# Splitting the second expert matrix during the first attention, 71 expert slots, a tile-by-tile second normalisation, and a routing stage with interleaved chains and a three-engine table

## The edit

- `w2` is loaded in two transfers and split in the first attention too. There are now 16 parts for both matrices, four of them behind each of the first four groups of heads; nothing is split at attention's end or in `route`. To make room, attention's buffers lie in `z`, and the rings of the first `attn_post` shrink.
- `experts` runs 71 slots instead of 72.
- `rms_logits` takes mean and root of each tile by itself on POOL, scales a tile 5 steps behind its load (9 before) and reads the logits once at the end.
- `route` interleaves its dependent chains, each operation waiting only for what it needs; the named one-hots of the table are made by ACT (5 of 8) and POOL (3 of 8), and DVE makes the other one-hots only. The expert of each slot is computed before the table is read.

```diff
 def attention(...):
-            PARTS=8
+            PARTS=16
+            split_tiles=[... for raw,high,_ in (first,second) for i in range(8)]
...
                 group(0,first=True)
-                if ahead:
-                    for i in range(PARTS//2): split(i)
+                for turn in range(4 if ahead else 0):
+                    if turn: group(0)
+                    for i in range(4*turn,4*turn+4): split(i)
...
-                    with pool.Fori(1,BATCH*GROUPS):
+                    with pool.Fori(4 if ahead else 1,BATCH*GROUPS):
                         group(0)
                 values(1)
                 if ahead:
-                    for i in range(PARTS//2,PARTS): split(i)
 def attn_post(...):
-        RL=8; ...
-        RY=3; RT=4; ...
+        RL=8 if last else 6; ...
+        RY=3; RT=4 if last else 3; ...
-                for n in range(NT+12):
-                    new,x,k=tiles(n,0,9,12)
+                KEEP=12 if last else 9
+                for n in range(NT+KEEP):
+                    new,x,k=tiles(n,0,7,KEEP)
 def rms_logits(...):
-        GROUPED,SCALED,TURNED,KEPT,OUT=GROUP+2,9,10,13,20
+        SCALED,KEPT=5,8
...
-                for t in range(0,NT,GROUP):
-                    pool.wait_ge(ms_ready,1).then_inc(ms_ready,-1)
-                    nc.gpsimd.tensor_tensor(rstd[:,t:t+GROUP],ms[:,t:t+GROUP],half[:],ALU.pow).then_inc(rstd_ready,1)
+                for t in range(NT):
+                    pool.wait_ge(squares,t+1)
+                    nc.gpsimd.tensor_scalar(ms[:,t:t+1],ss[:,t:t+1],1.0/DIM,RMS_EPS,ALU.mult,ALU.add).then_inc(ms_made,1)
+                    pool.wait_ge(ms_made,t+1)
+                    nc.gpsimd.tensor_tensor(rstd[:,t:t+1],ms[:,t:t+1],half[:],ALU.pow).then_inc(rstd_ready,1)
...
+                for n in range(NT+SCALED):
+                    if n<NT:
                         dve.wait_ge(rows_loaded[n%R],16).then_inc(rows_loaded[n%R],-16)
-                        weighted(0,n)
+                        weighted(0,n); issued+=1; firsts[n]=issued
+                    if n-2 in seconds:
+                        dve.wait_ge(dve_done,seconds[n-2])
+                        dve.sem_inc(rows_free,1); dve.sem_inc(z_ready,1)
+                    if n-1 in firsts:
+                        dve.wait_ge(dve_done,firsts[n-1])
+                        weighted(1,n-1); issued+=1; seconds[n-1]=issued
 def route(...):
-        Q=2*NT; PER_CHUNK=8; SCALED=6; CHUNKS=Q//PER_CHUNK
+        Q=2*NT; PER_CHUNK=8; SCALED=5; CHUNKS=Q//PER_CHUNK
-            if prepare:
-                @block.gpsimd
-                def _(pool):
-                    for i in range(8):
-                        ...
-                        nc.gpsimd.tensor_copy(high[:,at],raw[:,at].bitcast(F32)).then_inc(high_ready,1)
-                        pool.wait_ge(high_ready,1).then_inc(high_ready,-1)
-                        nc.gpsimd.tensor_tensor(raw[:,at],raw[:,at].bitcast(F32),high[:,at].bitcast(F32),ALU.subtract).then_inc(low_done,1)
+            @block.gpsimd
+            def _(pool):
+                for c in range(CHUNKS):
+                    pool.wait_ge(direct_free,1).then_inc(direct_free,-1)
+                    for i in range(SCALED,PER_CHUNK):
+                        nc.gpsimd.tensor_scalar(named[:,c%2,i,:],marks[:,0:SLOTS0],slotf[:,q:q+1],marks[:,128+q:129+q],ALU.is_equal,ALU.mult).then_inc(direct_ready,1)
...
-                def done(i):
-                    i.then_inc(dve_done,1); dve.wait_ge(dve_done,1).then_inc(dve_done,-1)
+                def do(i):
+                    i.then_inc(dve_done,1); issued+=1
+                    return issued
+                def after(count): dve.wait_ge(dve_done,count)
...
+                after(hit); hit=tt(e[:],e[:],key[:],ALU.mult)
+                after(upper); lower=ts(one[:,:,0,:],one[:,:,1,:],-1.0,1.0,ALU.mult,ALU.add)
+                after(hit); top=red(a[:,0],by_tile(e[:]),ALU.max)
+                guarded=ts(sg[:],mg[:],EPS,None,ALU.add)
...
+                for c in range(CHUNKS):
                     dve.wait_ge(hot_free,1).then_inc(hot_free,-1)
-                    V.tensor_tensor(in_slot[...],...); V.tensor_tensor(in_row[...],...)
-                    for i in range(SCALED,PER_CHUNK):
-                        V.tensor_scalar(named[:,c%2,i,:],...)
+                    dve.sem_inc(direct_free,1)
+                    slot_made=do(V.tensor_tensor(in_slot[...],...))
+                    after(row_made)
+                    if c>0: dve.sem_inc(row_ready,1)
+                    row_made=do(V.tensor_tensor(in_row[...],...))
+                    after(slot_made)
                     dve.sem_inc(hot_ready,1)
+                later=tt(ge[:],...); ...; do(V.tensor_copy(eid[:],ef[:]))
                 dve.wait_ge(table_full,1).then_inc(table_full,-1)
...
-                tt(ge[:],...); red(ef[:],...); ts(ef[:],...); done(V.tensor_copy(eid[:],ef[:]))
 def experts(...):
-        U=4
+        U=4; REST=USED%U                                  # USED=SLOTS0-1
```

More of the change, by code:

```diff
@@ L56, in attention @@
         if ahead:
-            w1,w1_d,w1h,w2,w2_d,held,held_d=ahead
-            w_loaded=[sem(f"w_loaded{i}") for i in range(2)]; high_ready=sem("high_ready"); low_done=sem("low_done"); held_loaded=sem("held_loaded")
-            PARTS=8
-            raw_flat,high_flat=(v[:].rearrange("p k n -> p (k n)") for v in (w1,w1h))
+            first,second,held,held_d=ahead
+            w_loaded=[sem(f"w_loaded{i}") for i in range(4)]; high_ready=sem("high_ready"); low_done=sem("low_done"); held_loaded=sem("held_loaded")
+            PARTS=16
+            split_tiles=[(raw[:].rearrange("p k n -> p (k n)")[:,1024*i:1024*i+1024],high[:].rearrange("p k n -> p (k n)")[:,1024*i:1024*i+1024]) for raw,high,_ in (first,second) for i in range(8)]
         S=ps("S",[128,3,2,512]); OP=ps("OP",[128,512]); TP=ps("TP",[128,512])
@@ L137, in _ @@
                 if ahead:
-                    for k in range(KC): sp.dma_start(w1[:,k,:].bitcast(F32),w1_d[128*k:128*k+128,:]).then_inc(w_loaded[k],16)
-                    sp.dma_start(w2[:].bitcast(F32),w2_d.rearrange("(k p) n -> p k n",p=128)).then_inc(held_loaded,16)
+                    for k in range(KC): sp.dma_start(first[0][:,k,:].bitcast(F32),first[2][128*k:128*k+128,:]).then_inc(w_loaded[k],16)
+                    for k in range(2): sp.dma_start(second[0][:,2*k:2*k+2,:].bitcast(F32),second[2][256*k:256*k+256,:].rearrange("(k p) n -> p k n",p=128)).then_inc(w_loaded[2+k],16)
                     for tile,value in zip(held,held_d): sp.dma_start(tile[:],value).then_inc(held_loaded,16)
@@ L871, in _ @@
-                for n in range(NT+OUT-TILES+1):
-                    first,second=n<NT,1<=n<=NT
-                    if first:
-                        dve.wait_ge(rows_loaded[n%R],16).then_inc(rows_loaded[n%R],-16)
-                        weighted(0,n)
[L876 to L887, removed]
+                firsts={}; seconds={}
@@ new lines, in ts, with red @@
+                def ts(o,x,s1,s2,o1,o2=ALU.bypass): return do(V.tensor_scalar(o,x,s1,s2,o1,o2))
+                def red(o,x,op): return do(V.tensor_reduce(o,x,AX.X,op))
+                top=red(a[:,0],by_tile(lm),ALU.max)
+                best=tt(mg[:],lu[:,:,0,:],lu[:,:,1,:],ALU.max)
+                after(top); less=tt(p[:],lm,over(a[:,0],GR),ALU.subtract)
+                after(best)
+                for i in range(PER): below=tt(d[:,:,i,:],lu[:,:,i,:],mg[:],ALU.subtract)
+                after(less); dve.sem_inc(p_ready,1)
@@ new lines, in _ @@
+                do(V.memset(zero[:],0.0)); do(V.tensor_copy(tri[:],trif[:])); made=do(V.memset(zeros[:],0.0))
+                after(below); dve.sem_inc(d_ready,1)
+                after(made)
+                dve.wait_ge(e_ready,1).then_inc(e_ready,-1)
+                total=red(a[:,1],by_tile(e[:]),ALU.add)
+                dve.wait_ge(pu_ready,1).then_inc(pu_ready,-1)
+                both=tt(sg[:],pu[:,:,0,:],pu[:,:,1,:],ALU.add)
+                after(total); inverse=do(V.reciprocal(whole[:],a[:,1]))
@@ new lines, in _ @@
+                after(both); both=do(V.reciprocal(sg[:],sg[:]))
+                after(inverse); groups=tt(p[:],e[:],over(whole[:],GR),ALU.mult)
+                after(both); tt(pu[:,:,0,:],pu[:,:,0,:],sg[:],ALU.mult)
+                scaled=tt(pu[:,:,1,:],pu[:,:,1,:],sg[:],ALU.mult)
+                after(groups); first=red(v[:,0],by_tile(p[:]),ALU.max)
+                after(scaled); best=tt(mg[:],pu[:,:,0,:],pu[:,:,1,:],ALU.max)
+                after(first); hit=tt(e[:],p[:],over(v[:,0],GR),ALU.is_equal)
@@ new lines, in _ @@
+                upper=tt(one[:,:,1,:],pu[:,:,1,:],pu[:,:,0,:],ALU.is_gt)
+                after(hit); hit=tt(e[:],e[:],key[:],ALU.mult)
+                after(upper); lower=ts(one[:,:,0,:],one[:,:,1,:],-1.0,1.0,ALU.mult,ALU.add)
+                after(hit); top=red(a[:,0],by_tile(e[:]),ALU.max)
+                guarded=ts(sg[:],mg[:],EPS,None,ALU.add)
```

(110 more changed lines are left out.)

199 lines of the change are left out of this document (72 added, 127 removed).

## The program it belongs to

```python
x = x + _layernorm(_L0_attn_ref(_layernorm(x), w_qkv, w_out))        # x: (4, 1024, 256), 16 heads
x = x + _layernorm(_L0_ffn_ref(_layernorm(x), ...))
...
def _L0_ffn_ref(z, norm_w, w_macro, w_micro, w1, w2):                # 8 experts: 4 groups of 2
    for _ in range(2):
        x = rmsnorm(z, norm_w).reshape(T, D)                         # T = 4096 tokens, D = 256
        macro = softmax(x @ w_macro.T)                               # the 2 best groups of 4
        micro = softmax(einsum('td,ged->tge', x, w_micro))           # the best expert in each
        combine = ...                                                # two weights per token
        h = silu(einsum('td,efd->tef', x, w1))                       # F = 512
        y = einsum('tef,edf->ted', h, w2)
        z = z + einsum('ted,te->td', y, combine)
    return z
```

## The kernel as it stood

| what | us |
|---|---|
| median of 3 runs | 3245.12 (3236.5 to 3247.27) |
| the profiled execution: its time; its span | 3236.0; 3234.2 |
| first attention, to the last TensorE work | 108 to 998 |
| `attn_post` 0, first TensorE work to logits | 1006.8 to 1093.4 |
| `route` 0, first to last DVE operation | 1095.0 to 1176.1 |
| of it: start to the first chunk of the table | 1095.0 to 1145.9 |
| of it: first chunk to the table read back | 1145.9 to 1171.3 |
| `experts` 0, 72 slots, to the next stage's table load | 1177.7 to 1466.9 |
| `rms_logits`, first square to the last logits | 1472.9 to 1535.6 |
| of it: behind the last square | 1521.3 to 1535.6 |
| `route` 1, first DVE operation to the first gather | 1537.3 to 1603.4 |
| of it: start to the first chunk of the table | 1537.3 to 1572.1 |
| of it: first chunk to the table read back | 1572.1 to 1597.1 |

### One profiled run, no edit

The page is one execution under the profiler, slowest core; times in us unless marked ns, Lnnn a source line. Parts: engine busy times, 40 slices in busy tenths (PEclk is TensorE's granted clock), DMA queues, the critical chain, the costliest instruction groups (busy, mean ns, idle before and its releaser), DMA issues. The chain is left out here.

```text
span 3234.2 us, 61604 instructions
## 1 busy us (share of the span) xinstructions
PE 2634.1 (81%) x16268; PEld 1572.2 (49%) x16269; DVE 1958.8 (61%) x4573; ACT 1603.0 (50%) x2512; POOL 1007.3 (31%) x1644
## 2 busy tenths in 40 slices
PE   8699999999987459995399967788888887828887
PEld 5333333333334348884288844444444444515554
DVE  3478888888884753335533354667777773866641
ACT  3277777777776433433243345466666664502112
POOL 1411111111123615541055544323333321603333
PEclk9699999999999769995599989799999997859999
DMA  4500101000004302215022257011111102713231
GB/s 168 185 21 14 26 14 26 20 20 20 20 10 124 93 25 67 69 60 157 9 68 69 67 172 247 17 27 26 26 26 26 26 20 69 239 46 99 84 102 62
DMA packets 275585, 215.57 MB, mean 67 GB/s; under 512 B 186477, under 2 KB 247409, under 8 KB 274676
## 3 DMA queue, kind: packets, MB, share of 16 engines
q1 hardware_dynamic: 245044, 136.40, 14.8%
q0 software_dynamic: 17920, 52.46, 5.1%
q10 hardware_dynamic: 12480, 25.17, 2.1%
HBM read 129.52 MB, written 85.98 MB: 67 GB/s over the span
## 5 line engine op out<-in xcount | busy, mean ns | idle before, releaser
L349 ACT ACTIVATE att_pr<-att_S 128x1024 f32<-128x1024 f32 (+1 forms) x896 | 836.0, 941 | 432.8 <-ACTq L356 429.6
L389 DVE TENSOR_REDUCE att_mparts<-att_S 128x2 f32<-128x1024 f32 x640 | 777.1, 1225 | 171.1 <-DVEq L385 167.2
L265 PE MATMUL att_S<-att_qT,att_kT 64*128 64x512 f32 (+3 forms) x1792 | 432.5, 474 | 45.9 <-PEq L260 44.1
L281 PE MATMUL att_OP<-att_pr,att_vn 128*32 128x512 f32 (+3 forms) x3584 | 454.1, 568 | 1.0 <-PEq L275 0.7
L253 PE MATMUL att_S<-att_kT,att_qT 64*128 64x512 f32 (+3 forms) x1792 | 392.3, 432 | 74.3 <-PEq L247 63.8
L265 PEld LDWEIGHTS att_S<-att_qT,att_kT 64*128 64x128 f32 x1792 | 175.9, 185 | 473.9 <-issue 462.5
L182 POOL COPY att_vn<-att_raw 128x256 f32<-128x256 f32 x64 | 25.4, 396 | 1010.8 <-POOLq L181 1010.8
L395 DVE CUSTOM_DVE_ANT_0 att_unused<-att_S,att_mask 128x128 f32<-128x128 f32 (+3 forms) x512 | 228.5, 488 | 76.1 <-DVEq L385 76.1
L253 PEld LDWEIGHTS att_S<-att_kT,att_qT 64*128 64x128 f32 x1792 | 189.4, 191 | 173.2 <-issue 167.0
L1093 POOL DMA_INDIRECT experts_xs<-scaled,ffn_source x144 | 140.3, 974 | 292.4 <-SPq L1086 134.7
L1190 DVE COPY experts_y<-experts_Y 128x256 f32<-128x256 f32 x144 | 61.2, 425 | 217.1 <-DVEq L1189 207.9
(11 more groups left out here) (296 smaller groups left out, 4928.8 us busy)
## 6 DMA issues: line engine op xcount, KB each, us to landing
att_raw<-qkv SPq DMA_DIRECT2D x96, 256.0 KB, 3.4
qkv<-qkv_y ACTq DMA_DIRECT2D x32, 384.0 KB
qkv<-qkv_y SPq DMA_DIRECT2D x32, 384.0 KB, 3.6
rows<-post_rows SPq DMA_DIRECT2D x32, 384.0 KB, 2.8
ffn_w<-in_w ACTq DMA_DIRECT2D x12, 1024.0 KB
ao<-att_aon SPq DMA_DIRECT2D x32, 256.0 KB, 2.8
post_at<-ao SPq DMA_DIRECT2D x64, 128.0 KB, 3.0
rms_rows<-mixed SPq DMA_DIRECT2D x32, 256.0 KB
```

Source lines behind the costliest of these rows:

```text
L265: mm=pe.matmul(S[:,b,h,f:512],kT[r,s,kt*128:kt*128+128],qT[r,s,c*512+f:c*512+512],start=True,stop=not diag)
L281: mm=pe.matmul(OP[32*j:32*j+32,f:512],vn[:,s,kt,h,:],pr[:,n%4,h,f:512],start=kt<2,stop=g in last_groups,skip_group_check=True)
L349: nc.scalar.activation(pr[:,n%4,:,f:512],S[:,ring["e",n],:,f:512],ACT.Exp,scale=exp_scale).then_inc(s_free[ring["e",n]],1)
L389: nc.vector.tensor_reduce(mparts[:,s,:,2*qt+half],S[:,b,:,0:width(qt,half)],AX.X,ALU.max).then_inc(end,1)
```

## A guess before measuring

Small VectorE operations in one chain were taken to bound the routings, TensorE, fed by POOL, attention. Gains of 65 us and costs of 38 us summed to -27 us, from 3245 to about 3218 us, range 3195 to 3243.

## On the chip

New time over old: 0.9838, so faster.

| | median, us | lowest to highest | runs |
|---|---|---|---|
| before | 3241.96 | 3236.5 to 3247.27 | 4 |
| after | 3189.08 | 3186.34 to 3196.74 | 4 |

The ratio after to before is 0.9838, with a 95% interval of 0.982 to 0.9855: the kernel became about 52.5 us faster. The profiled execution took 3191.04 us, its span 3189.2 us against 3234.2 us before.

The account below looks back on a forecast made before the run.

Parts of the forecast that it names:

- the price of the move: First attention: taking in the splits makes that stage 35 us longer, 31 us of TensorE stalls and perhaps 4 us of lower clock.
- TensorE stands 10.4 us, three times: First attention: POOL's 14.1 us of splits delay the prepared queries and keys, so TensorE stalls behind turns 1 to 3, 31 us.
- The 4 us of lower clock: First attention: the clock falls behind TensorE's stalls and costs perhaps 4 us.
- Removing the split from the first routing: First routing: without POOL's split of `w2`, the way to the first chunk falls from 50.9 to 34.8 us, 16 us gained.
- Interleaving: Both routings: interleaving hides most of the gap of about 0.15 us behind each VectorE operation, an estimated 9 us each.
- The table: Both routings: a chunk takes about 2.2 us instead of 3.1, with ACT at five products, 7 us gained in each.
- the last piece, behind the read-back: Both routings: computing the slots' experts early gains 2 us each.
- its sum of 52 us: Both routings: 16 us for the removed split plus 2 x 18 us, together 52 us gained.
- The second normalisation: Second normalisation: its tail of 14 us about halves, but row buffers come free later, 5 us gained.
- One expert slot fewer: Both expert stages: one slot fewer saves 4 us in each, 8 us together.
- The first `attn_post`, with its smaller rings: First `attn_post`: the smaller rings may cost 3 us.

## Review

### Why the forecast was too slow

- **The main cause.** The kernel gained 52.5 us because the two routings became 51.5 us shorter (82.1 to 48.0 and 65.5 to 48.1) and the two expert stages 7.3 us, while attention, into which the split of the second expert matrix was moved, became 2.0 us longer. In the sum of the forecast the routings and experts stand with 60 us, and they brought 58.8. The step that failed is the price of the move: 35 us were put against it.
- **The failed step: TensorE stands 10.4 us, three times.** The forecast laid 14.1 us of splits into the 8.1 us from POOL's copy of the values to TensorE's next turning of queries, of which the preparation takes 4.4 us. But the turning that follows is not that of the queries just prepared: POOL works one pair ahead. After the change the queries made ready at 204.67 us are turned at 222.71, with 18.0 us to spare, and the turning at 196.29 reads the queries of the pair before. TensorE's waits for turned queries and keys came to 19.9 us over the whole stage, before and after alike. With twelve of the sixteen parts, 42.5 us of splits, behind one group of heads instead of four parts behind each of three, TensorE stood once for 9.0 us and attention took 907.7 us instead of 897.2: splits do stall TensorE there, but by these figures only those longer than some 32 to 34 us. The error came from pairing two rows by nearness in time; that the turning at 221.35 us in the kernel before read the queries made ready 3.7 us earlier was never followed through the buffers. The 4 us of lower clock that were put behind the stalls did not come either: the granted clock in the two slices with these splits is 9 tenths or more, as it was.
- **Whether the 2.0 us are a cost at all is not shown.** Two more kernels with the same attention took 894.0 and 895.4 us for that stage, and the three that split none of the second matrix there 893.4 to 895.4 us. Beside the first four parts that the change adds, a product of VectorE takes 2.22 us instead of 0.28, and TensorE's scores wait for 1.7 us once. That wait stands in all four profiles of kernels that split at this place and in none of the other three; what it costs the stage is lost in the scatter.
- **Removing the split from the first routing: 16 us forecast, 21.4 us shown.** With that split put back into the changed kernel (and half of the first matrix's split back at attention's end), the kernel took 9.5 us more by the medians and 14.6 us by the ratios to the kernel before, and the way to the first chunk of the table 39.5 us instead of 18.1, for the same 69 VectorE operations. The forecast's 16 us are the difference of the two routings in the kernel before; that it is more in the changed kernel may come from the tighter chain, of which more stands beside POOL. VectorE's product of two inputs takes 2.42 us beside POOL's subtraction of 2.37 us and 0.28 without it, while a reduction that lies wholly within a subtraction takes 0.38 us, and 0.37 without. The Trainium skill, page "SBUF — State Buffer", section "Who interferes with whom", has this as an exclusive lock on a port pair that the two engines share: a VectorE instruction with two SBUF inputs contends with a GpSimd one that reads SBUF, and a reduction never does on trn2. The trace agrees with both. Operations with one input are not all spared: the addition of a constant on VectorE took 2.32 us beside another subtraction, and 0.21 us in the changed kernel, where POOL splits nothing.
- **Interleaving: 9 us forecast, 16.7 us measured in the second routing** (34.8 to 18.1 us to the first chunk of the table). Half of it is not interleaving: in the kernel before, with only the form of the wait changed (a wait on a count that grows, instead of one that takes the count down again), 8.0 us of it appeared, and the whole kernel became faster by a ratio of 0.9933 (0.9907 to 0.9959).
- **The table: 7 us less forecast, 2.7 us more measured** in the second routing (25.0 to 27.7 us). VectorE was taken for the engine that sets it, at 2.2 us a chunk. POOL set it: three one-hots of 1.07 us on average, 25.2 us busy of 27.7. With these one-hots back on VectorE and ScalarE the table took 20.2 us and the kernel 3172.05 us, a ratio to before of 0.9792 (0.9759 to 0.9824). The two misses of the routing, +7.7 in the chain and -9.7 in the table, cancel with the last piece, behind the read-back, which fell by 3.4 us where 2 were forecast; that its sum of 52 us was met (51.5) was luck in the parts.
- **The second normalisation: 5 us less forecast, 2.2 us more measured.** Its tail fell from 14.3 to 8.7 us, as forecast; but the squares were spread over 56 us instead of 48. The forecast saw that row buffers would come free later, and priced it at about 2 us; the squares show 8. With six row buffers instead of four the stage took 59.7 us, and the kernel 3169.61 us, a ratio to before of 0.9795 (0.9762 to 0.9828).
- **One expert slot fewer: 8 us forecast, 7.3 us measured.** The first `attn_post`, with its smaller rings, became 1.3 us longer where 3 were forecast.
- **What stays open.** In the two profiles the second layer, whose instructions are the same, is 7.9 us longer after the change. Over the seven profiles it took 1226.0 to 1241.3 us, and 1226.0 and 1229.5 us in two kernels that have it as the change does, against 1228.2 us before: this is scatter as far as the profiles show. The mean granted clock of that layer was 0.90 after and 0.91 before; what makes the scatter is not known.

### What to carry to other kernels

Before a price is put on work slipped between a producer and a consumer, follow one buffer from its writer to its reader: the reader next in time may belong to the round before, and then the room is a whole round longer (here 18.0 us left where none was seen). The same work of POOL was nearly free beside attention (2.0 us, no more than the scatter) and dear beside a chain of small VectorE operations (21.4 us), so look at what VectorE does in the place that the work is given. Handing a small share of the work to a third engine helps only if that engine finishes its share in the chunk's time: compare busy time with the stretch, engine by engine.

### What the runs showed of the hardware

- The form of a wait costs time. In a chain of dependent VectorE operations of 0.17 us each, a wait that takes the count down again gives 0.32 us from start to start, a wait on a growing count 0.205 us. With nothing else changed in the kernel before, the two routings together became 19.4 us shorter. The Trainium skill, page "VectorE: DVE Perf Modes", section "The DRAIN you can't avoid", reports eight copies that take the same time with a semaphore behind each as with one behind the last. No run here repeats that comparison; both chains here have a semaphore and a wait behind each operation, and what differs by 0.115 us is the form of the wait.
- POOL is held by VectorE as well. Its one-hot of 128x72 takes 0.604 us at the median and up to 2.516 us, as the view of its line in the kernel after shows (shortest, median, longest ns). In the first routing one runs from 1122.14 to 1124.09 us, 1.95 us, beside two-input one-hots of VectorE at 1122.02 and 1122.47; the next, with VectorE idle for most of it, takes 0.60 us.

```profile
L950 POOL TENSOR_SCALAR route_named<-ffn_marks,route_slotf x48: 601/604/2516, 1115.9 to 1547.8; 128x72 fp32r<-128x72 f32 x48
```
